# Attention over graph edges: three stages (scores, segment softmax, weighted messages) rewritten as one pass over batches of 18 slots

## The diff under test

The two tables become one, with key and message of a node and relation side by side in a row of 2 KB, and each slot gathers it once. A batch is 18 slots, or 9 pairs; scores are made in batch i while the softmax of batch i - 1 runs between them in small steps, and messages follow 11 pairs behind, their sums added 13 pairs behind. The softmax of one batch scans 125 elements in 72 rows, with the carries between rows and the running maximum of a segment that came from the batch before; where that maximum has risen, `rescale` scales the first node tile's sum. The weighting of messages moves from VectorE to ScalarE (8 activations and a copy per pair). The transposed one-hot is compared directly from a stored row of destinations rather than turned by TensorE. The working buffers lie in the space of `c.nodes`, so x is loaded there later, in `attention_output`.

```diff
+BATCH = 18
+PAIRS = BATCH // 2
+BATCHES = SLOTS // BATCH
+KVRING = 2 * BATCH
+ADD_LAG = 2 * (PAIRS + 4)
...
-                    for k, table in enumerate((c.key_table, c.msg_table)):
...
+                    to = c.kv_table.rearrange("(r n) d -> n r d", r=RELS)
+                    to = to[t * P:(t + 1) * P] if isinstance(t, int) else to[ds(t * P, P)]
+                    sp.dma_start(to, stage[:, b]).then_inc(stored[b], 16)
...
+    WEIGH = PAIRS + 2
+    SUM, ADD = WEIGH + 1, WEIGH + 2
+    N_DVE, N_PE, N_ACT = 23, 7, 3
...
+                for s in range(SLOTS):
+                    if s >= KVRING and s % 2 == 0:
+                        pool.wait_ge(weighted, (s - KVRING) // 2 + 1)
+                        pool.sem_inc(let_go, 1)
+                    pool.indirect_dma_start(kv[:, s % KVRING, :], None, c.kv_table,
+                                            bass.IndirectOffsetOnAxis(c.kv_idx[:, s:s + 1], 0))\
+                        .then_inc(filled[s % KVRING], 16)
...
+                def q_half(j, b, pp, side, t):
...
+                    mm = pe.matmul(c.ps[buf][0:P, side * D:(side + 1) * D], hot_t[:, pp % 3, side * P:(side + 1) * P],
+                                   flat(c.nodes_b[:, ds(t, 1), :]), start=True, stop=True, skip_group_check=True)
...
+                def sum_half(j, b, pp, side):
+                    if side == 0:
+                        pe.wait_ge(weighted, j + 1)
+                        pe.wait_ge(hot_ready, j + 1)
+                        if known(j, 2):
+                            pe.wait_ge(added, 2 * j - 2)
+                    mm = pe.matmul(c.ps[2 + 2 * ((b + pp) % 2) + side][0:P, 0:W], hot[:, pp % 3, side, :],
+                                   msg[:, pp % 3, side, :], start=True, stop=True)
...
+                def weigh(at):
...
+                    for side in range(2):
+                        for n in range(HEADS):
+                            act.activation(msg[:, pp % 3, side, n * DK:(n + 1) * DK],
+                                           kv[:, parity * BATCH + 2 * pp + side, D + n * DK:D + (n + 1) * DK], ACT.Copy,
+                                           scale=ext[:, parity, 2 * pp + side, n:n + 1])
+                    act.copy(msg[:, pp % 3, :, D:W], ext[:, parity, 2 * pp:2 * pp + 2, :]).then_inc(weighted, 1)
...
+                def turned_hot(at):
...
+                    v.tensor_scalar(hot_t[:, pp % 3, :], dl[:, parity, 2 * pp * P:2 * (pp + 1) * P], c.part[0:P, :], None,
+                                    ALU.is_equal).then_inc(hot_t_ready, 1)
...
+                def multiply(at):
...
+                    v.tensor_tensor(prod[:, buf], kv[:, first:first + 2, 0:D],
+                                    c.ps[buf][0:P, :].rearrange("p (j d) -> p j d", j=2), ALU.mult).then_inc(prod_done, 1)
...
+                    if (p, spot) == (0, 3):
+                        v.wait_ge(soft_mm, mm + 3)
+                        do(v.tensor_copy(carry[:, 0:1], cols_ps[:, 0:1]))
+                        do(v.tensor_tensor_scan(fwd, start, score_ps, carry[:, 0:1], ALU.add, ALU.max))
+                        do(v.tensor_tensor_scan(bwd[:, ::-1], end[:, ::-1], fwd[:, ::-1], -BIG, ALU.add, ALU.max))
...
+                    for p in range(PAIRS):
+                        now, ahead = behind(i, h, k, p, 0), behind(i, h, k, p, -2)
+                        weighing, late = behind(i, h, k, p, WEIGH), behind(i, h, k, p, ADD)
+                        if now is not None:
+                            multiply(now)
+                        softmax_step(i, h, k, p, 0)
+                        if now is not None:
+                            total_score(now)
+                        softmax_step(i, h, k, p, 1)
+                        if ahead is not None:
+                            turned_hot(ahead)
+                        softmax_step(i, h, k, p, 2)
+                        if weighing is not None:
+                            one_hots(weighing)
+                        softmax_step(i, h, k, p, 3)
+                        if late is not None:
+                            j, b, parity, uses, pp = late
+                            for side in range(2):
+                                r = 2 * p + side
+                                if r:
+                                    t = step_to(v, place, t + ((bits >> (4 + r)) & 1))
+                                if pp == 0 and side == 0:
+                                    rescale(b, t)
+                                add(j, parity, pp, side, t)
...
-        attention_scores(nc, c)
-        segment_softmax(nc, c)
...
-        weighted_messages(nc, c)
+        attention(nc, c)
```

More of the change, by code:

```diff
@@ L451, in _ @@
                             do(v.tensor_tensor(flag[:, :], taken(n), c.valid[:, :], ALU.mult))
+                            if n == "before":
+                                do(v.tensor_tensor(c.no_start[0:1, :], flag[0:1, 0:SLOTS:BATCH], c.valid[0:1, 0:SLOTS:BATCH],
+                                                   ALU.subtract))
                             do(v.tensor_scalar(flag[:, :], flag[:, :], -BIG, None, ALU.mult))
+                        do(v.tensor_scalar(c.valid[:, :], c.valid[:, :], BIG, -BIG, ALU.mult, ALU.add))
                     else:
@@ L712, in _ @@
                 in_steps(pe, (0, project_tile), (1, count), (1, relate))
[L715 to L727, removed]
@@ L730, in copy_rows @@
[L730 to L747, removed]
@@ L750, in copy_all_rows, with by_batches @@
[L750 to L763, removed]
+def by_batches(eng, body):
+    body(0, 0, 0)
+    body(1, 1, 0)
+    with eng.Fori(1, BATCHES // 2) as k:
+        body(2 * k, 0, k)
+        body(2 * k + 1, 1, k)
+    for i in range(BATCHES - 1, BATCHES + 2):
+        body(i, i % 2, i // 2)
@@ new lines, in behind, with some, step_to, attention @@
+def behind(i, h, k, p, lag):
+    d, pp = divmod(p - lag, PAIRS)
+    j = PAIRS * i + p - lag
+    if isinstance(i, int) and not 0 <= j < SLOTS // 2:
+        return None
+    return j, i + d, (h + d) % 2, k + (h + d) // 2, pp
+def some(table, s, n):
+    return table[:, s:s + n] if isinstance(s, int) else table[:, ds(s, n)]
+def step_to(eng, place, tile):
+    eng.reg_mov(place, tile)
+    return eng.snap(place, min_val=0, max_val=NODE_TILES - 1)
+def attention(nc, c):
+    W = D + EXTRA
+    WEIGH = PAIRS + 2
+    SUM, ADD = WEIGH + 1, WEIGH + 2
+    CH = HEADS * BATCH
+    R1 = BATCH + 1
+    N_DVE, N_PE, N_ACT = 23, 7, 3
@@ L767, in sb @@
             return ctx.enter_context(nc.sbuf_tensor(name, shape, dt))
[L768 to L776, removed]
+        kv = sb("kv_rows", [P, KVRING, 2 * D])
@@ new lines, in attention, with carve @@
+        dl = sb("dst_rows", [P, 2, BATCH * P], BF16)
+        space, at = flat(c.nodes), [0]
+        def carve(parts, n):
+            at[0] += n
+            return space[0:parts, at[0] - n:at[0]]
+        prod = carve(P, 2 * 2 * D).rearrange("p (b j d) -> p b j d", b=2, j=2)
+        msg = carve(P, 3 * 2 * W).rearrange("p (b j n) -> p b j n", b=3, j=2)
+        hot = carve(P, 3 * 2 * P).rearrange("p (b j n) -> p b j n", b=3, j=2)
+        hot_t = carve(P, 3 * 2 * P).rearrange("p (b n) -> p b n", b=3)
@@ new lines, in attention @@
+        flags = carve(CH, 2 * 2 * P).rearrange("p (b a e) -> p b a e", b=2, a=2)
+        score = carve(P, 2 * CH).rearrange("p (b h r) -> p b h r", b=2, h=HEADS)
+        ext = carve(P, 2 * BATCH * EXTRA).rearrange("p (b r n) -> p b r n", b=2, r=BATCH)
+        masked, gap = carve(P, CH), carve(P, CH)
+        factor = carve(P, HEADS)
+        fwd, bwd = carve(CH, P), carve(CH, P)
+        row_f, row_b = (carve(1, 2 * HEADS * R1).rearrange("p (a h r) -> p a h r", a=2, h=HEADS) for _ in range(2))
@@ new lines, in attention @@
+        out_f, out_b = carve(1, HEADS * R1), carve(1, HEADS * R1)
+        in_f, in_b = carve(1, CH), carve(1, CH)
+        drop, kept, kept1 = carve(1, HEADS), carve(1, HEADS), carve(1, HEADS)
+        first_hot = carve(1, P)
+        carry, total = carve(CH, 2), carve(CH, 2)
+        flag_rows = space[0:SLOT_P, 0:2 * SLOT_C * P].rearrange("p (k a e) -> p k a e", k=SLOT_C, a=2)
+        wide = c.both.bitcast(BF16).rearrange("p a t d -> p (a t d)")
+        dst_rows = wide[0:SLOT_P, 4 * SLOT_C * P:5 * SLOT_C * P].rearrange("p (k e) -> p k e", k=SLOT_C)
@@ new lines, in _, with body @@
+            @block.sync
+            def _(sp):
+                sp.wait_ge(rows_out, 3 * SLOT_C)
+                sp.dma_start(c.flag_dram.rearrange("(k p) a e -> p k (a e)", p=SLOT_P),
+                             flag_rows.rearrange("p k a e -> p k (a e)")).then_inc(rows_put, 16)
+                sp.dma_start(c.dst_dram.rearrange("(k p e) -> p k e", p=SLOT_P, e=P), dst_rows).then_inc(rows_put, 16)
+                sp.wait_ge(rows_put, 32)
+                def body(i, h, k):
+                    if isinstance(i, int) and i >= BATCHES:
+                        return
+                    if known(i, 2):
```

(147 more changed lines are left out.)

395 lines of the change are left out of this document (145 added, 250 removed).

## The program it belongs to

```python
q_att = jnp.einsum('nhd,rhde->rnhe', q, relation_att)
v_msg = jnp.einsum('nhd,rhde->rnhe', v, relation_msg)
aw_q_edge = q_att[etype, col_idx]
msg_edge = v_msg[etype, row_idx]
attn_score = jnp.sum(aw_q_edge * k[row_idx], axis=-1)
score = attn_score * (relation_pri[etype] / SQRT_DK)
m = jax.ops.segment_max(score, col_idx, num_segments=n)
ex = jnp.exp(score - m[col_idx])
denom = jax.ops.segment_sum(ex, col_idx, num_segments=n)
alpha = ex / denom[col_idx]
agg = jax.ops.segment_sum(alpha[..., None] * msg_edge, col_idx, num_segments=n)
```

## Where the time went without the edit

| what | value |
|---|---|
| median of 3 executions | 7,166.95 us (7,163.58 to 7,167.02) |
| the profiled execution | 7,148.17 us, span 7,146.4 us |
| PE (TensorE matmul) busy | 5,120.3 us, 72% |
| DVE (VectorE) busy | 3,642.8 us, 51% |
| POOL (GpSimd) busy | 2,863.2 us, 40% |
| ACT (ScalarE) busy | 1,514.5 us, 21% |
| DMA | 757 MB, 731,559 packets |

### Profiler output for the unedited kernel

How to read it: one execution, slowest core, us unless ns; L and a number is a source line. 1 busy time by engine, 2 the same in 40 slices (tenths; PEclk the granted TensorE clock), 3 DMA queues, 4 the chain that set the end, 5 groups by cost and what they waited for, 6 DMA issues and landing times. The chain is left out here.

```text
span 7146.4 us, 123261 instructions
## 1 busy us (share of the span) xinstructions
PE 5120.3 (72%) x23751; PEld 3691.3 (52%) x23752; DVE 3642.8 (51%) x9143; ACT 1514.5 (21%) x4077; POOL 2863.2 (40%) x2299
## 2 busy tenths in 40 slices
PE   3588799677736777696299719947778777777775
PEld 1233699444413334334288514536666666666665
DVE  4566533566656665202322130066766676667775
ACT  3233111222201110002022100123332333223331
POOL 1000000587838884000300030048882888458870
PEclk9855799666655556899599859978888898888888
DMA  2222333333333331130388623134442444344441
GB/s 100 94 83 84 104 118 116 91 85 85 85 94 83 83 84 47 82 135 15 87 269 262 196 60 135 78 86 119 119 118 77 119 120 119 91 105 121 119 118 56
DMA packets 731559, 757.42 MB, mean 106 GB/s; under 512 B 418209, under 2 KB 626839, under 8 KB 727917
## 3 DMA queue, kind: packets, MB, share of 16 engines
q1 hardware_dynamic: 437115, 459.12, 20.3%
q0 software_dynamic: 291200, 293.85, 16.2%
q10 hardware_dynamic: 3130, 3.20, 0.1%
HBM read 613.21 MB, written 140.07 MB: 105 GB/s over the span
## 5 line engine op out<-in xcount | busy, mean ns | idle before, releaser
L1939 POOL DMA_INDIRECT rel_got<-x_table,tile_src x1275 | 1588.0, 1245 | 1183.2 <-POOLq L2297 536.5
L2001 PE MATMUL banks<-rel_hot,rel_msg 125*128 125x150 f32 x5880 | 1232.1, 339 | 362.1 <-ACT rel_msg L1973 360.5
L2001 PEld LDWEIGHTS banks<-rel_hot,rel_msg 125*128 125x128 f32 x5880 | 988.2, 224 | 469.4 <-DVE acc L2029 335.2
L725 POOL DMA_INDIRECT keys<-key_table,rows_a x450 | 547.6, 1217 | 1156.5 <-issue 1094.1
L1973 ACT ACTIVATE rel_msg<-rel_prod 125x256 f32<-125x256 f32 x1470 | 612.0, 417 | 1392.6 <-DVE rel_prod L2042 1364.5
L2029 DVE TENSOR_TENSOR acc<-acc,banks 128x300 f32 x1470 | 685.6, 466 | 233.0 <-PE banks L2001 217.3
L2042 DVE TENSOR_TENSOR rel_prod<-rel_got,banks 125x256 f32<-125x256 f32 x1470 | 610.6, 416 | 372.1 <-issue 241.9
L1268 PE MATMUL banks<-sum_adj,nodes 125*128 125x500 f32 (+1 forms) x1400 | 557.9, 558 | 168.1 <-DMA sum_adj<-adj 168.0
L725 POOL DMA_INDIRECT got_b<-msg_table,rows_b x450 | 559.2, 1243 | 236.1 <-ACT rows_b L735 141.6
L1986 PE MATMUL banks<-ew_parts,rel_attr 99*125 99x256 bf16 x1470 | 470.4, 320 | 243.8 <-DMA rel_attr<-attr_parts 241.4
L1027 PE MATMUL banks<-msg_b,hot_b 125*125 125x264 f32 x900 | 484.1, 663 | 220.2 <-DVE msg_b L1051 201.7
(11 more groups left out here) (363 smaller groups left out, 7169.6 us busy)
## 6 DMA issues: line engine op xcount, KB each, us to landing
w<-in_w SPq DMA_DIRECT2D x226, 512.0 KB
sum_adj<-adj SPq DMA_DIRECT2D x24, 3173.8 KB
rel_attr<-attr_parts SPq DMA_DIRECT2D x1470, 46.9 KB, 2.9
adj<-adj_stage SPq DMA_DIRECT2D x125, 317.4 KB
key_table<-stage SPq DMA_DIRECT2D x25, 1000.0 KB
msg_table<-stage SPq DMA_DIRECT2D x25, 1000.0 KB
rel_got<-x_table,tile_src POOLq DMA_INDIRECT x1275, 4.1
attr_parts<-nodes SPq DMA_DIRECT2D x10, 1992.2 KB
```

Source lines behind the costliest of these rows:

```text
L725: pool.indirect_dma_start(ring[:, r, :], None, table, bass.IndirectOffsetOnAxis(rows[:, r:r + 1], 0)).then_inc(filled[r], 16)
L1939: pool.indirect_dma_start(got[:, t % TRING, :], None, table, bass.IndirectOffsetOnAxis(c.tile_src[:, t:t + 1], 0))\
L2001: mm = pe.matmul(c.ps[6 + r % 2][:, k * COLS:(k + 1) * COLS], msg[:, r % BUFS, k * 128:(k + 1) * 128], hot[:, r, :], start=True, stop=True)
```

## Measured

Run time went down by 6.2%.

The new kernel takes 6,717.28 us (median of 4, 6,709.22 to 6,751.29) where the kernel before takes 7,166.99: the ratio is 0.938 (0.935 to 0.942), a saving of about 450 us. The profiled execution took 6,714.59 us, with a span of 6,712.5 us.

What follows compares the result with a forecast made beforehand. Gather issue was taken to bound both old passes. The new pass: VectorE 600 + softmax 275 = 875, plus 100 of waits and 80, about 1,060 in place of 1,490 us; total 6,740 us, 8 in 10 between 6,580 and 6,920.

Steps and rivals of the forecast that it cites:

- What bounded the kernel: Two passes of the kernel before: the gather queue sets the pace, about 450 x 1.5 = 680 us a pass whatever its arithmetic.
- A 2 KB row is issued as fast as a 1 KB row: Gathers on GpSimd: row size does not change issue time, so the price of a pass's gathers is paid once, not twice.
- The new limit: The one new pass: VectorE with its softmax round trips should be the limit, GpSimd no longer.
- The arithmetic of VectorE, about 600 us: VectorE in the one pass: 881 us, less 191 of weighting moved to ScalarE and perhaps 90 from pairing, leaves about 600.
- The softmax, 25 x 11 = 275 us: Each batch's softmax on VectorE: some 25 short operations, seven behind TensorE results, 9 to 12 us a batch, 275 us.
- TensorE, about 710 us near a clock of 0.8: TensorE's scores and sums: 945 us at a clock of about 0.6 become about 710 as denser work raises the clock.
- The two engines now wait for each other: I add 100 us.: The one new pass: VectorE and TensorE wait for each other, adding 100 us.
- Filling, draining, the start and x, 80 us: Filling and draining the 11-pair lag, turning the flags at the start and loading x later cost another 80 us.

## Afterwards

### Why the prediction was right, and where it was not

The main cause of the saving is that GpSimd now issues 450 gathers, not 900. The kernel before ran two passes at the pace of their gathers, and the new one gathers each 2 KB row once. Two runs show it from both sides. With key and message gathered separately again inside the new single pass, the kernel took 7,107 us, 390 of the 450 us back. With half the gathers taken out of the kernel before, its arithmetic unchanged, it took 6,811 us, 359 less.

- **What bounded the kernel.** The prediction read from the idle compute engines, and from 0.30 us ahead of every gather that nothing explained, that a pass costs 450 x 1.5 = 680 us whatever it computes. Right: VectorE's waits for gathered rows were 357.5 us, and are 14.7 now; in both passes of the kernel before GpSimd issued gathers back to back, 0.30 us apart.
- **A 2 KB row is issued as fast as a 1 KB row.** Taken as an assumption, right: 1.214 us against 1.217, and still 0.30 us before the next.
- **The new limit.** The prediction named VectorE with the round trips of its softmax to TensorE, and GpSimd no longer. VectorE is right: with the weighting of messages put back on it, 0.60 us more a pair, the kernel took 94 us more; with half the gathers taken out of the new kernel, only 70 less. The round trips are not: see the softmax.
- **The arithmetic of VectorE, about 600 us.** Measured as 225 pairs of 2.82 us, 634 us.
- **The softmax, 25 x 11 = 275 us.** The size is near, the working was not. A batch with no jump of the loop at either end takes about 36.1 us where nine full-pace pairs would take 25.4: 10.7 us, or 268 for 25 batches. The prediction made up about half of its 11 us of waits for TensorE's results (seven of 0.73 us, 5.1 us a batch); these waits came to 0.9 us a batch, 22.6 in all. VectorE's own 23 short operations take 6.1 us a batch by their mean times, and 2.0 of the 10.7 us belong to the loop's form, as the batch takes 34.1 us with the loop written out. That 268 came out near 275 is luck. Leaving the maximum out gave back 195 us: in its place many pairs lengthened from 2.82 to about 3.03 us.
- **TensorE, about 710 us near a clock of 0.8.** The granted clock was 0.78 through most of the new pass; the busy time of the two matmul groups is 640 us. The higher clock alone accounts for a fall to about 720, an estimate from the clocks of the stretches; the rest is open.
- **"The two engines now wait for each other: I add 100 us."** This step failed. Outside the softmax, VectorE's waits for TensorE within the pass come to 4.9 us. In their place stands a cost that the prediction did not name: at the ten jumps back of the loop VectorE stops for 7.4 to 8.9 us each, 79 us in all, and TensorE then waits for VectorE. With the loop written out the stops were gone and the kernel took 6,588 us, 129 less. The total came out near (6,717 against 6,740 us) because the stops happen to be about as long as the waits that did not come: that is luck.
- **Filling, draining, the start and x, 80 us.** The first multiply starts 28 us into the pass, the first rows are waited for 14.7 us, the drain after the last multiply takes 33, and x is waited for 10.5: about 86.

That the turn of the loop makes the stops is shown by the written-out loop. That they are instruction fetch is argued. The instruction queue moved 76 packets in the pass and 4 in the score pass of the kernel before, whose loop has a short body; but the written-out loop took in as many packets (82 by two queues, against 81) and did not stop, so it would be the fetch that can begin only at the jump, not fetching as such. The stops also go with the traffic of the gathers: 3.6 to 5.0 us with half the gathers (80 GB/s over most of the pass), 6.2 to 8.0 with the weighting back on VectorE (122 GB/s), 7.4 to 8.9 in the new kernel (134 GB/s), 7.1 to 9.8 without the maximum (165 GB/s). The Trainium skill, "Runtime: NRT & Kernel Launch", section "Instruction fetch mechanics", says that a taken branch whose target lies outside the fetched window has to wait for a fetch of it; the written-out loop agrees, 8.2 us of such idle time in place of 85.8.

Left open: why the written-out loop gains another 51 us. Some 13 of them are shorter compares for the transposed one-hot, and some 31 are shorter idle times ahead of three operations of VectorE, at the start of the softmax and ahead of the one-hot. Waits against a register's value and the register arithmetic of the looped form are candidates for the second part; no run here takes them apart.

### What to carry to other kernels

When idle compute engines wait for gathers that GpSimd issues back to back, count the issues and not the bytes: a gather of 125 rows cost the same at 2 KB as at 1 KB a row, and merging two tables was worth 390 us here. Then ask what the freed pass will run into; here it was VectorE's own stream, where one more operation of 0.6 us a pair cost 94 us, so work belongs on an engine that is ahead. And look at the start of each turn when a loop's body grows long (some 150 operations of VectorE a turn in this kernel): here a long idle time with "issue" on one engine, back at every turn, with the others waiting for that engine, was a cost of the loop and not of the data.

### What the hardware showed that was not expected

A jump back of the loop cost VectorE 7.4 to 8.9 us beside the full stream of gathers (134 GB/s over most of the pass), and 3.6 to 5.0 us with half the gathers.

The compare of 250 columns that builds the transposed one-hot takes 0.34 us, but 0.56 us in many pairs near the end of a batch, which then last 3.03 us, exactly two gathers. The timeline of the kernel after shows how the two lie:

```profile
1608.39 1.21 POOL L826 DMA_INDIRECT kv_rows<-kv_table,kv_idx  x1 [0.30 <-ACT nodes L960]
...
1609.13 0.56 DVE L1000 TENSOR_SCALAR nodes<-dst_rows,part 125x250 f32<-125x250 bf16 x1
```

```profile
1730.01 1.21 POOL L826 DMA_INDIRECT kv_rows<-kv_table,kv_idx  x1 [0.30 <-issue]
1730.02 0.34 DVE L1000 TENSOR_SCALAR nodes<-dst_rows,part 125x250 f32<-125x250 bf16 x1
```

Started 0.74 us into a gather, the compare ends 0.09 us after it; started together with a gather, it takes its usual 0.34 us. The whole trace has this form. All 87 compares that take over 0.42 us start 0.55 to 0.86 us into a gather and end 0.08 to 0.10 us after it; of the 62 shorter ones that start inside a gather, 46 start in its first 0.51 us and the others 0.9 us into it or later. The same holds without the maximum, where 134 stretched compares start 0.53 to 0.82 us into a gather and end 0.08 to 0.10 us after it. So it is the gather's last part that holds the compare up, and a pair that is held up this way keeps step with two gathers, although no row is waited for. With half the gathers such pairs near the end of a batch went at 2.82 us. The Trainium skill, "SBUF — State Buffer", section "Who interferes with whom", says that VectorE in its two-port performance modes and GpSimd contend for a shared pair of ports under an exclusive lock, so that whichever issues first has the pair and the other is blocked. The stretched compares would fit a lock that is held from about 0.5 us into a gather to its end, not over the whole of its span in the profile; that it is this lock is argued, as no run here isolates it.
